# A decoder layer on eight cores: running sums of two sequences as matmuls, and four more batches of minima on GpSimd

### What does this kernel compute?

```python
# mixer: conv, SiLU, three projections, a decaying sum in chunks of 32 tokens
dt = clip(softplus(dt_raw + dt_bias), 0.001, 2.0)
v_in = rope(v) * dt
L = clip(cumsum(-dt, in chunk), -20, 0); L_st = L - max(L)
cum_scaled = cumsum(exp(-L_st) * v_in, in chunk)
chunk_out = exp(L_st) * cum_scaled
cum_decay = clip(cumsum(L at chunk end, over chunks), -80, 0)
ncd = clip(cum_decay - max(cum_decay), -20, 0)
seeds = chunk_out[at chunk end] * exp(-ncd)
carries = cumsum(seeds, shifted by one chunk) * exp(ncd)
final = chunk_out + carries * exp(L)
x = layernorm(x + x + (mix_heads(final) * sigmoid(gate_raw)) @ out_proj_w)
# attention, 16 heads of 8: of 128 scores a query keeps its 32 largest
scores = Q @ K.T / sqrt(8)
scores = where(among top_k(scores, 32), scores, -inf)
x = layernorm(x + softmax(scores) @ V @ Wo + bo)
# feed-forward 128 -> 512 -> 128 on values rounded to fixed point
x = layernorm(x + ffn(x))
```

### What does the change do?

For the 3rd and 4th sequences (`BY_TOKEN = 2`) the projections of dt and v come out with tokens on partitions. The four scans of this group are replaced by matmuls with 0/1 matrices (running sum within a chunk, sum over chunk ends, running sum, sum over earlier chunks), each followed by a copy or by exponentials on ScalarE and products on GpSimd; the result is then turned back. The bias of dt enters through a matmul. Batches 8, 10, 12 and 14 join `BY_BITS`. Biases that were tensors filled with one number are plain numbers; the ranking's per-partition bias becomes a third matmul and the number -31. Tables of 128x768 are loaded for this; x, the context and the output are laid out by token in memory. `signs` is cut in two steps, and `ORDER` is written anew. `IDLE` and `WARM`, the counts of unused matmuls, stay.

```diff
-BY_BITS = (1, 3, 5, 7, 9, 11, 13,)
+BY_BITS = (1, 3, 5, 7, 8, 9, 10, 11, 12, 13, 14)
...
+BY_TOKEN = 2
+EXP_CEIL, HOP_MAX = 2.0 ** 60, float(np.exp(20.0))
...
+    source, token = np.arange(S)[:, None], np.arange(S)[None, :]
+    same, ends = source // CHUNK == token // CHUNK, source % CHUNK == CHUNK - 1
+    run = same & (source <= token)
+    upto = ends & (source >= CHUNK) & (source // CHUNK <= token // CHUNK)
+    past = ends & (source // CHUNK < token // CHUNK)
...
+            sp.dma_start(tok[:, :], by_token[:, :]).then_inc(q["ffn_w_loaded"], 16)
...
+                ins = self.e.tensor_tensor(vin[:, c], vrot[:, c], dt_[:, c], ALU.mult)
+                if g == BY_TOKEN:
+                    self.st.done(ins)
+                    self.st.wait()
+                    self.e.wait_ge(*m[g].at("shrink_ready"))
+                    ins = self.e.tensor_tensor(lifted[:, c], vin[:, c], rise[:, c], ALU.mult)
+                ins.then_inc(m[g].sem("vin_ready"), 1)
...
+            def chunk_caps(self, g):
+                c = cols(MIXER_GROUPS[g])
+                self.e.wait_ge(*m[g].at("fade_ready"))
+                self.st.done(self.e.tensor_scalar(grow[:, c], grow[:, c], HOP_MAX, 1.0, ALU.min, ALU.max))
+                self.st.done(self.e.tensor_scalar(shed[:, c], shed[:, c], 1.0, 1.0 / HOP_MAX, ALU.min, ALU.max))
+                self.st.wait()
+                self.e.wait_ge(*m[g].at("ecar_ready"))
+                self.capped[g] = self.st.done(
+                    self.e.tensor_tensor(shed[:, c], shed[:, c], ecar[:, c], ALU.mult))
+            def settle(self, g):
+                c = cols(MIXER_GROUPS[g])
+                self.e.wait_ge(*m[g].at("scan_copied", 2))
+                self.e.wait_ge(*m[g].at("ecar_ready"))
+                self.st.done(self.e.tensor_tensor(settled[:, c], summed[:, c], ecar[:, c], ALU.mult))
+                self.st.wait()
+                self.e.tensor_tensor(seed_rows[:, c], settled[:, c], grow[:, c], ALU.mult)\
+                    .then_inc(m[g].sem("seeds_ready"), 1)
+            def carry_by_token(self, g):
+                c = cols(MIXER_GROUPS[g])
+                self.e.wait_ge(*m[g].at("scan_copied", 3))
+                self.st.wait(self.capped[g])
+                self.st.done(self.e.tensor_tensor(carried[:, c], carried[:, c], shed[:, c], ALU.mult))
+                self.st.wait()
+                self.e.tensor_tensor(final_rows[:, c], settled[:, c], carried[:, c], ALU.add)\
+                    .then_inc(m[g].sem("seeds_ready"), 1)
...
+                st.done(g_.affine_select(before[:, :], ones[:, :], pattern=[[1, P]], compare_op=ALU.is_gt,
+                                         fill=0.0, base=0, channel_multiplier=-1))
+                st.wait()
+                st.done(g_.tensor_scalar(before[:, :], before[:, :], 2.0, 0.0, ALU.mult, ALU.add))
...
+                c = cols(which)
+                if g == BY_TOKEN:
+                    a.wait_ge(*m[g].at("cc_ready"))
+                    a.activation(rise[:, c], cc[:, c], ACT.Exp).then_inc(m[g].sem("shrink_ready"), 1)
+                    a.activation(ecar[:, c], cc[:, c], ACT.Exp, scale=-1.0).then_inc(m[g].sem("ecar_ready"), 1)
+                    return
...
+                    a.wait_ge(*m[g].at("scan_made", 2))
+                    a.activation(grow[:, c], wide(TURN_BANK[g], which), ACT.Exp)
+                    a.activation(shed[:, c], wide(TURN_BANK[g], which), ACT.Exp, scale=-1.0)\
+                        .then_inc(m[g].sem("fade_ready"), 1)
+                    return
...
+            def scan_copy(g, n, out_):
+                which = MIXER_GROUPS[g]
+                a.wait_ge(*m[g].at("scan_made", n))
+                return copy(out_[:, cols(which)], wide(TURN_BANK[g], which))
...
+            def nonzeros(u):
+                n = u % MARKS
+                a.wait_ge(q["signs_made"], u + 1)
+                a.activation(nonzeroT[:, n, :], signT[:, n, :], ACT.Square).then_inc(q["nonzeros_made"], 1)
...
             def barred(u):
                 a.wait_ge(q["ranked"], u + 1)
-                if u == 0:
-                    a.wait_ge(q["late_loaded"], 16)
                 wait(a, q["probsT_ready"], u - MARKS + 1)
-                a.activation(barredT[:, u % MARKS, :], ps_rank[:, RANK_AT], ACT.Relu, bias=rank_from)\
+                a.activation(barredT[:, u % MARKS, :], ps_rank[:, RANK_AT], ACT.Relu, bias=1.0 - TOPK)\
                     .then_inc(q["barred_made"], 1)
...
                 t.wait_ge(q["in_w_loaded"], 16)
-                mm(wide(TURN_BANK[g], which), win_sb[:, I_DT:I_DT + D], xc[:, c])\
-                    .then_inc(m[g].sem("dtraw_ready"), 1)
+                if g != BY_TOKEN:
+                    mm(wide(TURN_BANK[g], which), win_sb[:, I_DT:I_DT + D], xc[:, c])\
+                        .then_inc(m[g].sem("dtraw_ready"), 1)
+                    return
+                t.wait_ge(q["ffn_w_loaded"], 64)
+                mm(wide(TURN_BANK[g], which).rearrange("p (b d) -> p b d", d=D), ones[0:1, :],
+                   dtb_rows[0:1, :].unsqueeze(1).broadcast_to([1, len(which), D]), stop=False)
+                for j, b in enumerate(which):
+                    ins = mm(TURN_BANK[g][:, token(j)], xc[:, token(b)], win_sb[:, I_DT:I_DT + D],
+                             start=False, stop=(b == which[-1]))
...
+                if g == BY_TOKEN:
+                    for j, b in enumerate(which):
+                        ins = mm(V_BANK[g][:, 2 * D * j:2 * D * (j + 1)], xc[:, token(b)], win_sb[:, I_V:I_V + 2 * D])
+                    ins.then_inc(m[g].sem("vraw_ready"), 1)
+                    return
...
+            def sum_rows(g, rows, over, made, n=1):
+                which = MIXER_GROUPS[g]
+                t.wait_ge(*m[g].at(made, n))
+                mm(wide(TURN_BANK[g], which), rows, over[:, cols(which)]).then_inc(m[g].sem("scan_made"), 1)
+            def sum_dt(g):
+                sum_rows(g, run_rows, dt_, "dt_ready")
+            def sum_chunks(g):
+                sum_rows(g, ends_rows, cc, "cc_ready")
+            def sum_state(g):
+                t.wait_ge(*m[g].at("fade_ready"))
+                sum_rows(g, run_rows, lifted, "vin_ready")
+            def sum_carry(g):
+                sum_rows(g, past_rows, seed_rows, "seeds_ready")
+            def turn_final(g):
+                t.wait_ge(*m[g].at("seeds_ready", 2))
+                for j, b in enumerate(MIXER_GROUPS[g]):
+                    ins = t.transpose(TURN_BANK[g][:, token(j)], final_rows[:, token(b)], ident)
+                ins.then_inc(m[g].sem("scan_made"), 1)
             def mix(g):
...
-                t.wait_ge(q["signs_made"], 2 * u + 1)
+                t.wait_ge(q["signs_made"], u + 1)
                 mm(ps_rank[:, RANK_AT], by_sign[:, :], signT[:, n, :], stop=False)
-                t.wait_ge(q["signs_made"], 2 * u + 2)
+                mm(ps_rank[:, RANK_AT].rearrange("p (j s) -> p j s", j=HG), before[:, :],
+                   half[:, :].unsqueeze(1).broadcast_to([P, HG, S]), start=False, stop=False)
+                t.wait_ge(q["nonzeros_made"], u + 1)
...
+    per_core = {'x': arr('x').reshape(CORES, SB, S, D).transpose(0, 2, 1, 3),
+                'ctx': arr('ctx_1024').reshape(CORES, SB, S, D).transpose(0, 2, 1, 3)}
```

More of the change, by code:

```diff
@@ L74 @@
 C_COS, C_SIN, C_HD, C_HM, C_BO = 0, 128, 256, 264, 280
-C_RANK = C_BO + D
-C_N = C_RANK + 1
+C_N = C_BO + D
+K_COS, K_SIN, K_DTB, K_RUN, K_ENDS, K_PAST = (D * j for j in range(6))
+K_N = 6 * D
 W_Q, W_K, W_OUT_T, W_OUT, W_V, W_O = (D * j for j in range(6))
@@ L122 @@
[L122 to L141, removed]
@@ L147 @@
[L147 to L165, removed]
-    top.93 top.83 barred.19 x2.0 scores_copy.25 signs.20 top.86 top.89 top.87 top.90 highs.24 lows.24 exps.19
@@ new lines @@
+    project_v.0 mk.0 chunk_cum.0 decays.0 bias.0 chunk_decay.0 state.0 idle.0 chunk_exps.0 rms.1 warm.3 gate_exp.0
+    seed.0 squares.2 carry_cum.0 gate_cap.0 carry.0 xs.1 gate_sigmoid.0 mix.0 ctxT_copy.1 warm.4 bias_copy.0 mk_copy.0
+    gated.0 rms.2 project_out.0 xs_turn.1 raw_start.0 mixer_sum.0 xn.1 first_raw.0 clip_xn.1 mixer_rstd.0 conv.1
+    first_scores.0 mixer_offset.0 x1.0 top.0 v_attn_copy.0 x1_turn.0 falls.0 x1T_copy.0 conv_exp.1 top.1 project_q.0
+    conv_cap.1 q_first.0 xs.2 top.2 conv_sigmoid.1 scores.1 xs_turn.2 idle.1 silu.1 top.3 scores_copy.1 xn.2 highs.1
@@ new lines @@
+    project_dt.1 gaps.0 lows.1 q_second.0 project_values.1 top.4 dt_exp.1 clip_xn.2 scores.2 v_copy.1 top.5
+    project_kv.1 dt_cap.1 scores_copy.2 project_gate.1 rope.1 top.6 q_third.0 turn_gaps.0 scores.3 softplus.1 conv.2
+    q_fourth.0 cum.1 scores_copy.3 cap_cum.1 k_copy_high.1 decay.1 highs.2 chunk_cum.1 signs.0 vin.1 scores.4 top.8
+    conv_exp.2 idle.2 chunk_decay.1 idle.3 top.12 conv_cap.2 nonzeros.0 weigh.0 lows.2 scores_copy.4 top.9 gate_exp.1
+    scores.5 chunk_exps.1 decays.1 top.7 rank.0 state.1 scores_copy.5 seed.1 barred.0 gaps.1 conv_sigmoid.2
@@ new lines @@
```

(57 more changed lines are left out.)

223 lines of the change are left out of this document (126 added, 97 removed).

### What does the profiler show before the change?

The page is one execution under the profiler, slowest core; times in us unless marked ns, Lnnn a source line. Parts: engine busy times, 40 slices in busy tenths (PEclk is TensorE's granted clock), DMA queues, the critical chain, the costliest instruction groups (busy, mean ns, idle before and its releaser), DMA issues.

```text
span 128.1 us, 3290 instructions; the slowest of 8 cores (126.8 to 128.1 us)
## 1 busy us (share of the span) xinstructions
PE 112.5 (88%) x772; PEld 86.3 (67%) x772; DVE 112.1 (88%) x728; ACT 106.4 (83%) x350; POOL 83.6 (65%) x191
## 2 busy tenths in 40 slices
PE   6776899987998989898999999999989999999960
PEld 4454467854765678767868588777777977887640
DVE  5437579799999999979999999999999999998543
ACT  4365968999889999978997898999889999899532
POOL 6823655588998899987988767377647666651010
PEclk9999999999999999999999999999999999999998
DMA  3783000000000000000000000000000000100001
GB/s 65 171 261 123 2 10 3 0 0 0 0 0 3 5 0 0 3 0 3 0 5 3 0 3 5 0 3 0 3 0 5 0 0 3 44 5 0 0 0 41
DMA packets 3068, 2.45 MB, mean 19 GB/s; under 512 B 229, under 2 KB 2794, under 8 KB 3050
## 3 DMA queue, kind: packets, MB, share of 16 engines
q1 hardware_dynamic: 2906, 2.18, 6.2%
q10 hardware_dynamic: 144, 0.07, 0.2%
HBM read 1.99 MB, written 0.26 MB: 18 GB/s over the span
## 4 chain that ended last, share of the span: by engine, by line
PE 35%; POOL 17%; ACT 17%; issue 11%; DVE 11%; DMA 6%; SPq 2%; POOLq 0%; ACTq 0%; DVEq 0%
PE ps_scores L1559 7%; PE ps_ctx L1559 6%; DMA x_sb<-in_x 6%; PE ps_probsT L1559 5%; POOL gap L813 5%; PE ps_rank L1796 4%; PE ps_rank L1559 3%; PE ps_b L1559 3%; DVE top L913 3%; ACT barredT L1407 3%; DVE split L933 3%; ACT signT L1398 2%; POOL fall L823 2%; ACT sc_sb L1147 2%; PE ps_d L1559 2%
## 5 line engine op out<-in xcount | busy, mean ns | idle before, releaser
L913 DVE MAX8 top<-split 128x8 f32<-128x128 f32 (+1 forms) x180 | 37.2, 257 | 0.8 <-DVE split L933 0.8
L933 DVE MATCH_REPLACE8 split<-top,split 128x64 f32<-128x64 f32 (+1 forms) x120 | 28.2, 242 | 0.0
L813 POOL TENSOR_TENSOR gap<-sc_sb,top 128x256 f32<-128x256 f32 x31 | 19.7, 638 | 9.1 <-DVE top L913 7.5
L1559 PE MATMUL ps_scores<-kmaskT,qT 128*128 128x256 f32 x62 | 20.3, 409 | 1.6 <-ACT sc_sb L1147 0.8
L823 POOL TENSOR_TENSOR fall<-sc_sb,top 128x256 f32<-128x256 f32 x31 | 18.9, 616 | 3.3 <-PE ps_probsT L1559 2.9
L1559 PE MATMUL ps_probsT<-ident_sb,fall 128*128 128x128 f32 x124 | 19.8, 282 | 0.9 <-POOL fall L823 0.5
L1559 PEld LDWEIGHTS ps_probsT<-ident_sb,fall 128*128 128x128 f32 x124 | 16.7, 191 | 2.2 <-issue 1.0
L1559 PEld LDWEIGHTS ps_ctx<-vaug,prT 128*128 128x128 f32 x120 | 15.5, 191 | 0.7 <-ACT prT L1424 0.5
L1407 ACT ACTIVATE barredT<-ps_rank,cst 128x256 bf16<-128x256 f32 x31 | 14.6, 470 | 1.3 <-PE ps_rank L1559 1.1
L1559 PE MATMUL ps_ctx<-vaug,prT 128*128 128x9 f32 x120 | 15.5, 246 | 0.0
L1796 PE MATMUL ps_rank<-ident_sb,gap 128*128 128x128 f32 x62 | 12.6, 285 | 2.7 <-ACT barredT L1407 1.6
(11 more groups left out here) (343 smaller groups left out, 268.7 us busy)
## 6 DMA issues: line engine op xcount, KB each, us to landing
w_sb<-in_w SPq DMA_DIRECT2D x2, 256.0 KB
wts<-in_weights SPq DMA_DIRECT2D x2, 192.0 KB, 5.2
win_sb<-in_in_proj_w SPq DMA_DIRECT2D x1, 256.0 KB, 5.2
cst<-in_late SPq DMA_DIRECT2D x1, 204.5 KB, 5.3
x_sb<-in_x SPq DMA_DIRECT2D x1, 192.0 KB, 7.9
ctx_sb<-in_ctx SPq DMA_DIRECT2D x1, 192.0 KB, 8.0
out<-out_sb SPq DMA_DIRECT2D x1, 128.0 KB, 1.8
out<-out_sb SPq DMA_DIRECT2D x2, 64.0 KB, 1.6
```

The lines of the kernel that those rows point to most:

```text
L813: g_.tensor_tensor(gap[:, u % MARKS, :, :], sc_sb[:, s, :, :], top[:, s, :, TOPK - 1:TOPK].broadcast_to([P, HG, S]), ALU.subtract)\
L913: ins = v.max(top[:, s, j, 8 * r:8 * r + 8], left(j))
L933: ins = v.match_replace(after(j), top[:, s, j, 8 * r:8 * r + 8], left(j), TAKEN)
L1559: return t.matmul(out_, lhsT, rhs, start=start, stop=stop)
```

### How fast was the old version?

| before | |
|---|---|
| median of 3 runs (lowest, highest) | 129.99 us (129.19, 130.34) |
| profiled execution, span of the slowest core | 128.1 us (core 6; all cores 126.8 to 128.1) |
| granted TensorE clock, mean by core | 0.988 to 1.000 |
| busy: TensorE, VectorE, ScalarE, GpSimd | 112.5, 112.1, 106.4, 83.6 us |
| VectorE busy, 0 to 20 us | 11.94 us |
| VectorE busy, 116 us to the end | 6.44 us |
| the two short scans of the 3rd and 4th sequences (128x7, 128x8) | 0.266 and 0.175 us |
| GpSimd, the two integer operations of one batch of minima | 0.726 and 0.725 us |
| TensorE, one f32 matmul 128x256 of the scores | 0.409 us |

### What was predicted before the run?

VectorE was taken to bound the kernel where the change acts. From 130.0 us, 3.8 us leaving VectorE came off and 1.3 us eaten by TensorE and GpSimd was added: 127.5 us, range 125.4 to 130.2 us.

### Did it help?

Change in run time: +0.72%.

| | before | after |
|---|---|---|
| median of all runs (lowest, highest) | 130.13 us (129.16, 130.58), 20 runs | 132.32 us (130.05, 133.67), 20 runs |
| ratio, 95% interval | | 1.0072 (1.0037 to 1.0107) |
| busy on the profiled core: TensorE, VectorE, ScalarE, GpSimd | 112.5, 112.1, 106.4, 83.6 us | 116.3, 110.8, 103.9, 91.4 us |

The ratio leaves out executions that lie far above the fastest one of their kernel. The change itself makes many such executions, so the medians (1.7% apart) are further apart than the ratio says. The kernel did not get faster: by the ratio it is 0.7% slower.

What follows compares the result with a forecast made beforehand.

Steps and rivals of the forecast that it cites:

- third ranking matmul: One added bf16 matmul per unit on TensorE, 31 in all, 8.6 us; mostly hidden while TensorE waits for ScalarE's nonzero marks.
- The start and the tail, where VectorE waits, stay nearly as they are: At both ends of the kernel, where VectorE waits, the prediction expected nearly no change in time.
- together 3.8 us: Work leaving VectorE, minima 1.64 us and scans 2.2 us, should come off the end: about 3% of the time.
- the four batches of minima: Four of VectorE's seven full-width batches go to GpSimd, taking 4 x 409 ns = 1.64 us off VectorE.
- the scans: VectorE's scans of the 3rd and 4th sequences go: 1.085 + 0.672 us plus about 0.44 us, 2.2 us.
- The 1.3 us that the prediction let TensorE and GpSimd eat: Added work on these two engines, both nearly full in places, was to cost about a third of the gain.
- plain-number bias: ScalarE's ranking Relu without a tensor bias was to take 387 ns instead of 470, 31 x 83 ns = 2.6 us back.
- GpSimd's 1.45 us for each batch: GpSimd gets 4 x 1.45 us of minima, in a stretch where it is busy for 9.4 of 15 us.
- about even: ScalarE's load: about 3.5 us added by four copies and wider exponentials, 2.6 us back from the Relu bias.
- the other side: Strongest case for slower: 6 of the third matmul's 8.6 us exposed, 132.2 us; slower by over 1% had chance 0.13.
- late scores of the 3rd and 4th sequences: Their longer chain (matmul, copy, GpSimd, matmul, five times) would bring scores late; part of the 132.2 us case.

### Why was the prediction wrong?

The forecast was 127.5 us; the median of all executions was 132.32, against 130.13 for the kernel before. The range of 125.4 to 130.2 us did not hold it, and it fell on the other side. Three terms (1.7 and 0.6 us, and 2.5 - 0.6 = 1.9 us that VectorE's relief fell short) make up 4.2 of the 4.7 us between what was forecast (2.5 us quicker) and what came (2.2 us slower); the other 0.5 us stays open, as said at the end.

**1. The clock, which the sum had no term for: about 1.7 us. This is the main cause of the slower median.** The new order put eight unused matmuls, which the kernel before ran right behind the first ranking, ahead of it. TensorE then waited 1.27 us for GpSimd's `gap` at 28 us, was busy for 0.64 of 2 us, and on some cores went to 1.2 GHz at about 31.7 us, for 3.41 or 6.83 us. The slowest core sets the time, so it is enough that one of eight falls: in 16 of 20 executions a core spanned more than 129 us. With these matmuls put back behind the ranking and nothing else changed, no core did in 10 executions, and the median was 130.43 us: 0.5 us over the kernel before beside it (129.93), where it had been 2.2 us over. The hole makes the fall frequent, but is not needed for it: with the matmuls back and something else changed (steps of the start reordered, or the third ranking matmul out), three kernels had one or two cores at half clock from about 32 us, behind waits of no more than 0.78 us, the longest in the kernel that kept the clock too. The Trainium skill, "TensorE: Matmul & The Clock Gate", Part 1 (What's actually happening), says that the throttled state is the default and that activity releases it; the trace agrees on two cores, with 0.50 granted behind the hole and 1.00 ahead of it; on the six others the same hole left 1.00. What failed is that the prediction had no step for this: it took the unused matmuls as unchanged, since their count was, and their place had changed.

**2. "The start and the tail, where VectorE waits, stay nearly as they are": the start (from the first squares of x to the first MAX8) did not; 0.6 us against the kernel before, 0.9 us against what the changed kernel can do.** VectorE waits there, but waiting for something is what makes a stretch sensitive to the order of the engine it waits for. The new order had ScalarE copy a masked K (0.82 us) ahead of the exponentials of the first group; its scan waited 0.6 us for them, and the first MAX8 came 0.55 us later. With the unused matmuls put back, TensorE's and ScalarE's old order in the start, and one copy of ScalarE's moved behind work that was ready before it, the start took 13.55 us instead of 14.49, and the kernel 129.51 us instead of 130.43. That kernel has every part of the change and a ratio of 0.9951 (0.9922 to 0.9980) to the kernel before. So what the change computes is slightly quicker, and the order of steps that came with it took that back and more. The tail did stay as it was (13.20 us before and 13.32 after from the 253rd MAX8 to the end).

**3. VectorE's relief was mis-sized: "together 3.8 us", less 1.3 us, against 0.6 us from the first MAX8 to the end.** The direction was right: this stretch went from 110.42 to 109.82 us. VectorE's busy time fell by 1.3 us on the slowest cores (112.1 to 110.8), not by 3.8.

For the four batches of minima the sum took 4 x 409 ns = 1.64 us; with them put back on VectorE this stretch grew by only 0.54 us. The instructions overlap: with the minima between, the first MAX8 on a batch started 0.65 us behind the maxima, and without them still 0.45 us behind. So VectorE was busy for 0.96 us less, and 0.3 us of that came back as waits for ScalarE's score copies (0.8 us with the batches back, 1.1 without).

For the scans the sum took 2.2 us. In their own stretch, from the 25th to the 97th MAX8, 1.95 us really went. But 0.9 us was lost ahead of it, where the mixer of the 2nd sequence runs: its last scan had moved into that stretch and took 0.56 us (0.17 before), and the scan that makes its state took 0.90 us (0.78 before; core 7). Why they grew was not tried by itself.

The 1.3 us that the prediction let TensorE and GpSimd eat was of the right size: with the minima back on VectorE, and so its instructions as before, the 156 MAX8 of the attention behind the mixer still took 0.9 us longer than in the kernel before (56.83 against 55.90). What makes it is open. Moving three score copies earlier on ScalarE changed nothing (109.84 us against 109.80): the waits for the copies fell from 1.0 to 0.5 us, and 0.4 us of waits for GpSimd's minima took their place. TensorE was busy for 14.73 of 15 us from 90 to 105 us (14.22 before), and its share of the chain that ended last went from 35% to 49%; that it is now the bound there is argued from these rows, not shown by a run.

**4. What was right.** The third ranking matmul is mostly hidden, as forecast. With its 31 copies out, and the tensor bias back, the stretch behind the first MAX8 got 0.9 us longer, not shorter. The bias cost ScalarE 31 x 92 ns = 2.9 us in that run, so the estimate for what was exposed of the matmul is 2.9 - 0.9 = 2.0 us at most, and may be nothing. A copy lasts 277 ns, but the next matmul starts 0.11 us behind its start, and without the 31 TensorE was busy for only 1.0 us less. The plain-number bias was sized well: `barredT` went from 470 to 385 ns, 31 x 85 ns = 2.6 us of ScalarE. The Trainium skill, "ScalarE: Activation LUTs" (What ACT_TABLE_LOAD costs), gives about 93 ns for each per-partition operand of an ACTIVATE; the trace has 85. GpSimd's 1.45 us for each batch was right too (728 and 725 ns). ScalarE did better than "about even": it was busy for 103.9 us, against 106.4 before.

The prediction named the other side with a time close to the one that came (132.2 us), but that is luck. It rested on an exposed third matmul and on late scores of the 3rd and 4th sequences; the first is excluded at that size, and the stretch in which these sequences' mixer runs got shorter by 1.95 us.

What stays open is the other 0.5 us. With the unused matmuls put back, the time from the first squares to the end is that of the kernel before (124.29 against 124.25 us). But the slowest core spans 0.25 us more (128.34 against 128.09 us, means), and the device time is more than that span by 2.06 us instead of 1.77 (medians). For the last kernel, 129.51 us, it is 2.45 us: its spans are 1.3 us shorter than those of the kernel before beside it (127.18 against 128.47 us), and its time only 0.8 us. Nothing here shows what lies outside the spans.

### What carries over to other kernels?

When a diff rewrites the order of the steps, look for matmuls whose output is not used, and ask what TensorE has to do between the stretch they left and the next thing it waits for: their place can be worth more than the arithmetic the change moves. A stretch in which the bounding engine waits is not safe: list what each of its waits hangs on, and read the new order of that engine up to there. Count an instruction taken from a full engine by how much nearer the instructions around it can move, not by its length: the one behind may have to wait for the output of the one ahead. Expect part of the rest back as waits for an engine that is nearly full too.

### What did the runs show of the hardware?

- A wait of TensorE of 1.27 us, with 0.64 us busy in 2 us, was followed 2.3 us after its end by half clock on one core of the profiled execution (on another in the same way); all eight run the same program and have this wait, and on six the full clock stayed until the tail. Where no wait there was over 0.78 us, one or two of eight cores still fell at about 32 us in three kernels, and none in four others. A hole of 2.97 us in the start was followed by half clock on all eight.
- Away from the tail the half clock lasted 3.41 or 6.83 us, in every kernel profiled here.
- Half clock on TensorE for 6.83 us made the core 2.3 us later (from the first MAX8 to the end 112.15 us, against 109.8 on the cores that kept the full clock until the tail); for 3.41 us 1.2 us (110.98).
- VectorE's instructions overlap: one of 0.42 us had the next 0.33 us behind its start, and where the next reads its output, 0.45 us behind; so 409 ns in the groups is not what leaves the engine. The Trainium skill, "VectorE: DVE Perf Modes" (The DRAIN you can't avoid), says that a next operation that is not held starts earlier than the flush of the one before would allow; the trace agrees.
